# A two-layer network on eight cores: expert blocks, scan stage and weight precision rearranged

**Trace summary.** The page is one execution under the profiler, slowest core; times in us unless marked ns, Lnnn a source line. Parts: engine busy times, 40 slices in busy tenths (PEclk is TensorE's granted clock), DMA queues, the critical chain, the costliest instruction groups (busy, mean ns, idle before and its releaser), DMA issues. The chain is left out here.

```text
span 5132.2 us, 57175 instructions; the slowest of 8 cores (5038.6 to 5132.2 us)
## 1 busy us (share of the span) xinstructions
PE 3677.2 (72%) x20064; PEld 1788.5 (35%) x20064; DVE 2017.5 (39%) x2265; ACT 1396.7 (27%) x2300; POOL 919.0 (18%) x799
## 2 busy tenths in 40 slices
PE   4099889995256888898854199999992557676566
PEld 2044344442113555555532044444440223222222
DVE  4111111112438888988855111111113345555433
ACT  3011111110115343633313011111110013677610
POOL 0512222211224000400000522222213120000011
PEclk8599999997557999999976599999996568888877
DMA  8799999984312444444443799999976230000112
GB/s 257 163 186 192 187 185 179 193 173 147 89 68 76 134 138 138 131 137 140 137 160 126 163 189 191 191 192 193 194 151 198 110 79 16 5 5 6 40 59 70
DMA packets 222962, 691.45 MB, mean 135 GB/s; under 512 B 25937, under 2 KB 45617, under 8 KB 222172
## 3 DMA queue, kind: packets, MB, share of 16 engines
q0 software_dynamic: 94272, 323.58, 35.5%
q1 hardware_dynamic: 126108, 355.82, 20.9%
q10 hardware_dynamic: 2304, 8.39, 0.5%
HBM read 794.29 MB, written 148.03 MB: 184 GB/s over the span
## 5 line engine op out<-in xcount | busy, mean ns | idle before, releaser
L488 PE MATMUL me_pm<-me_xT,me_w 128*128 128x512 bf16 x3840 | 878.2, 391 | 150.9 <-ACT me_h L517 68.3
L502 PE MATMUL me_po<-me_w,me_h 128*128 128x512 bf16 x3840 | 860.9, 381 | 47.9 <-issue 29.1
L517 ACT ACTIVATE me_h<-me_pm,me_b 128x512 bf16<-128x512 f32 x480 | 324.5, 687 | 1515.5 <-PE me_pm L488 1370.3
L488 PEld LDWEIGHTS me_pm<-me_xT,me_w 128*128 128x128 bf16 x3840 | 381.9, 100 | 642.3 <-issue 220.4
L888 PE MATMUL mb_py<-mb_s,mb_dg 128*128 128x512 f32 x1024 | 507.2, 618 | 129.1 <-DVE mb_s L934 121.0
L529 DVE COPY me_xT<-me_ptr 128x1024 bf16<-128x1024 bf16 x120 | 82.4, 687 | 1198.3 <-PE me_ptr L474 1000.3
L502 PEld LDWEIGHTS me_po<-me_w,me_h 128*128 128x128 bf16 x3840 | 370.3, 98 | 491.4 <-issue 75.1
L912 PEld LDWEIGHTS mb_pu<-mb_mt,mb_zh 128*128 128x128 bf16 x6144 | 355.8, 99 | 249.2 <-issue 248.9
L912 PE MATMUL mb_pu<-mb_mt,mb_zh 128*128 128x128 bf16 x6144 | 390.8, 221 | 61.7 <-DVE mb_s L945 32.1
L934 DVE TENSOR_TENSOR mb_s<-mb_s,mb_cbc 128x1024 f32<-128x1024 f32 x256 | 378.2, 1477 | 134.8 <-DMA mb_cbc<-c_scr 113.4
L546 DVE TENSOR_TENSOR me_y<-me_po,me_b 128x512 f32<-128x512 f32 x240 | 164.6, 690 | 674.9 <-PE me_po L502 541.2
(11 more groups left out here) (193 smaller groups left out, 3010.5 us busy)
## 6 DMA issues: line engine op xcount, KB each, us to landing
mb_cbc<-c_scr SPq DMA_DIRECT2D x256, 512.0 KB, 3.9
yslots<-me_y SPq DMA_DIRECT2D x120, 512.0 KB
x_scr<-x_sb SPq DMA_DIRECT2D x64, 512.0 KB, 2.6
me_x<-xslots SPq DMA_DIRECT2D x30, 1024.0 KB
x_sb<-x_scr SPq DMA_DIRECT2D x48, 512.0 KB, 4.9
xslots<-mf_zero SPq DMA_DIRECT2D x1, 15360.0 KB, 54.4
x_sb<-x_in SPq DMA_DIRECT2D x1, 8192.0 KB, 29.4
y_scr<-mb_y SPq DMA_DIRECT2D x16, 512.0 KB, 5.4
```

Source lines behind the costliest of these rows:

```text
L488: i = e.matmul(pm[nh % 3][:], w1[b % 2][:, fc * DHID + hc * 128:fc * DHID + hc * 128 + 128], xT[b % 2][:, sl(fc, BS)], start=(fc == 0), st ...
L502: i = e.matmul(po[no % 3][:], h[:, hc * BS + tk * 128:hc * BS + tk * 128 + 128], w2[b % 2][:, hc * D + half * 512:hc * D + half * 512 + 51 ...
L517: e.activation(out=h[:, sl(hc, BS)], in_=pm[nh % 3][:], func=AF.Relu, bias=b1[b % 2][:, hc:hc + 1]).then_inc(M.hf.up(), 1)
```

**Old kernel.**

- time, median of 3 runs: 5115.91 us (5061.8 to 5138.3)
- profiled execution, its own time: 5134.09 us
- its span (slowest core): 5132.2 us
- mean granted TensorE clock, by core: 0.839 to 0.862
- TensorE, VectorE, ScalarE, GpSimd busy: 3677.2, 2017.5, 1396.7, 919.0 us
- DMA queue q0 (GpSimd's), q1: 35.5%, 20.9% of 16 engines
- HBM read, written: 794.29 MB, 148.03 MB
- y products, first block of mixture 2 to the last of it: 2940 to 3877 us
- scans: about 1540 to 2642 us

**Reference program.**

```python
x = x + 0.5 * moe(layernorm(x))      # mixture 1
x = x + ssm(layernorm(x))            # scans
x = x + 0.5 * moe(layernorm(x))      # mixture 2, same weights
x = x + 0.5 * lora(layernorm(x))     # x @ (W + up_aux lora_up lora_down down_aux).T + b
x = x + attention(layernorm(x))
x = x + 0.5 * lora(layernorm(x))

def moe(x):     # 2048 rows a core, D = 1024, 8 experts, the best 2 of each row, hidden 2048
    cw = top-2 of softmax(x @ gate_W), normalised
    out = x + sum over e of cw[:, e:e+1] * (relu(x @ W1[e] + b1[e]) @ W2[e] + b2[e])

def ssm(x):     # 1024 channels, N = 16 states each
    Bm = x @ W_B.T + b_B;  Cm = x @ W_C.T + b_C;  Delta = softplus(x @ W_Delta.T + ...)
    A_bar = exp(A * Delta);  B_bar = 1/A * (A_bar - 1) * Bm
    state = state * A_bar + x * B_bar       # over 2048 positions
    y = sum over n of state * Cm
```

**Change tried.** Rows of C have three semaphores instead of one, and a load waits for its buffer alone. Blocks 0 to 7 belong to experts 0 to 7 and load by plain DMAs; only the overflow blocks gather by indices. W1 of block 0 is loaded in the front. During the scans GpSimd issues 64 transfers that write both weights to memory as bf16; mixture 2 reads these, in 18 blocks of 384 rows. The term B C / A is stored (B C, 16 x 2048) and applied in the addition stage after the scans, into which the preparation of the layer 1 weight, a stage of its own after mixture 2 before, is merged.

```diff
-NB, BS = 15, 512
+    r.bs, r.nb = bs, (2 * S - 8) // bs + 8
+    r.first = m.sb("me_w1", [128, NC * DHID], BF16)
+def of_expert(wr, k):
+    return wr.rearrange("(cc q) h -> q cc h", q=NE * 128)[k * 128:(k + 1) * 128]
...
 # mixture front, GpSimd
+            e.dma_start(r.first.rearrange("p (cc h) -> p cc h", h=DHID), of_expert(r.w1, 0)).then_inc(M.pre.up(16), 16)
...
 # experts, GpSimd
-                for j in range(8):
-                    e.indirect_dma_start(w1[k][:, sl(j, DHID)], None, st.W1r, rows(j)).then_inc(w1s[k].up(16), 16)
+                if 1 <= b < 8:
+                    e.dma_start(w1[k].rearrange("p (cc h) -> p cc h", h=DHID), of_expert(r.w1, b)).then_inc(w1s[k].up(16), 16)
...
+                if b < 8:
+                    e.dma_start(w2[k].rearrange("p (cc h) -> p cc h", h=DHID), of_expert(r.w2, b)).then_inc(w2s[k].up(16), 16)
...
+                else:
+                    for j in range(8):
+                        e.indirect_dma_start(w2[k][:, sl(j, DHID)], None, r.w2, rows(j)).then_inc(w2s[k].up(16), 16)
...
 # stage before the scans: x is stored at once; TensorE, VectorE and GpSimd lose gterm, gmul and the subtraction
-            for t in range(NT):
-                e.wait_ge(M.gm.h, M.gm.at(t + 1))
-                e.tensor_tensor(out=xs(t), in0=xs(t), in1=tmp[t % 2][:], op=ALU.subtract).then_inc(M.xsub.up(), 1)
...
+            e.dma_start(st.x_scr.rearrange("(n p) d -> p n d", p=128),
+                        c.x.rearrange("p (n d) -> p n d", d=D)).then_inc(M.xst.up(16), 16)
...
+                e.dma_start(st.cb_scr[:, sl(G, 512)], cb[G % 2][:]).then_inc(M.cbst.up(16), 16)
...
 # scans
-                if j:
-                    e.wait_ge(M.cld.h, M.cld.at(16 * j))
                 if j >= 3:
                     e.wait_ge(M.pc.h, M.pc.at(j - 2))
                 e.dma_start(cbc[j % 3][:], bass.AP(tensor=st.c_scr.tensor, offset=n * S + h * HT,
-                                                   ap=[[0, 128], [1, HT]])).then_inc(M.cld.up(16), 16)
+                                                   ap=[[0, 128], [1, HT]])).then_inc(cl[j % 3].up(16), 16)
...
+            def convert(i):
+                e.wait_ge(M.scan.h, M.scan.at(4 * i + 1))
+                src, dst = ((st.W1r, st.W1b), (st.W2r, st.W2b))[i % 2]
+                e.dma_start(dst[sl(i // 2, 256), :], src[sl(i // 2, 256), :]).then_inc(M.cv.up(16), 16)
...
 # addition stage: loads of x and y two in flight; WT in four parts; per tile
+            def token_tile(t):
...
+                e.tensor_tensor(out=tmp[t % 2][:], in0=g.zh[:, sl(t, D)], in1=pgt[t % 2][:], op=ALU.mult).then_inc(M.gm.up(), 1)
...
+                e.tensor_tensor(out=xs, in0=xs, in1=yb[t % 4][:], op=ALU.add).then_inc(M.add.up(), 1)
...
+                e.tensor_tensor(out=xs, in0=xs, in1=tmp[t % 2][:], op=ALU.subtract).then_inc(M.add.up(), 1)
...
 # build_nc
-        stage_mamba_add(nc, c, st, MB)
-        r = moe_mem(c)
+        stage_mamba_add(nc, c, st, MB, g, LP)
+        r = moe_mem(c, 384, st.W1b, st.W2b)
...
-        stage_l1ffn_prep(nc, c, st, LP)
```

More of the change, by code:

```diff
@@ L338, in _ @@
             total = w[1].rearrange("p (e i) -> p e i", i=NT)[:, :, NT - 1]
-            e.tensor_scalar(out=n8[0][:], in0=total, scalar1=0.0, scalar2=None, op0=ALU.is_gt).then_inc(own.up(), 1)
-            for k in range(1, 4):
+            e.tensor_scalar(out=n8[0][:], in0=total, scalar1=float(BS), scalar2=None, op0=ALU.is_gt).then_inc(own.up(), 1)
+            for k in range(2, -(-S // BS)):
                 done()
@@ L403, in stage_moe_experts @@
     m.hi = SB_HI
-    w1 = [m.sb("me_w1", [128, NC * DHID], BF16) for _ in range(2)]
+    BS, NB = r.bs, r.nb
+    NK = BS // 128
+    w1 = [r.first, m.sb("me_w1", [128, NC * DHID], BF16)]
     w2 = [m.sb("me_w2", [128, 16 * D], BF16) for _ in range(2)]
@@ L407, in stage_moe_experts @@
     b2 = [m.sb("me_b2", [128, D], F32) for _ in range(2)]
-    xin = [m.sb("me_x", [128, 4 * D], BF16) for _ in range(2)]
+    xin = [m.sb("me_x", [128, NK * D], BF16) for _ in range(2)]
     xT = [m.sb("me_xT", [128, NC * BS], BF16) for _ in range(2)]
@@ L412, in stage_moe_experts @@
     w1s, w2s, b1s, xs_ = (M.w1a, M.w1b), (M.w2a, M.w2b), (M.b1a, M.b1b), (M.xa, M.xb)
+    w1n, w2n = [0] * NB, [0] * NB
+    for b in range(NB):
+        w1n[b] = (w1n[b - 2] if b >= 2 else 0) + (0 if b == 0 else 16 if b < 8 else 128)
+        w2n[b] = (w2n[b - 2] if b >= 2 else 0) + (32 if b < 8 else 144)
     with ExitStack() as ex, nc.Block() as block:
@@ L428, in _ @@
                     e.wait_ge(M.hf.h, M.hf.at(16 * (b - 1)))
-                for j in range(8):
-                    e.indirect_dma_start(w1[k][:, sl(j, DHID)], None, st.W1r, rows(j)).then_inc(w1s[k].up(16), 16)
-                e.indirect_dma_start(b1[k][:], None, st.b1r, rows(0)).then_inc(b1s[k].up(16), 16)
-                if b >= 2:
[L433 to L438, removed]
+                if 1 <= b < 8:
+                    e.dma_start(w1[k].rearrange("p (cc h) -> p cc h", h=DHID), of_expert(r.w1, b)).then_inc(w1s[k].up(16), 16)
+                if b < 8:
+                    e.dma_start(b1[k][:], st.b1r[sl(b, 128), :]).then_inc(b1s[k].up(16), 16)
+                else:
+                    for j in range(8):
+                        e.indirect_dma_start(w1[k][:, sl(j, DHID)], None, r.w1, rows(j)).then_inc(w1s[k].up(16), 16)
+                    e.indirect_dma_start(b1[k][:], None, st.b1r, rows(0)).then_inc(b1s[k].up(16), 16)
+                if b >= 2:
+                    e.wait_ge(M.of.h, M.of.at(2 * NK * (b - 1)))
+                    e.wait_ge(M.ye.h, M.ye.at(2 * NK * (b - 1)))
+                if b < 8:
+                    e.dma_start(w2[k].rearrange("p (cc h) -> p cc h", h=DHID), of_expert(r.w2, b)).then_inc(w2s[k].up(16), 16)
+                    e.dma_start(b2[k][:], bass.AP(tensor=st.ffn_b2.tensor, offset=b * D,
+                                                  ap=[[0, 128], [1, D]])).then_inc(w2s[k].up(16), 16)
+                else:
+                    for j in range(8):
+                        e.indirect_dma_start(w2[k][:, sl(j, DHID)], None, r.w2, rows(j)).then_inc(w2s[k].up(16), 16)
+                    e.indirect_dma_start(b2[k][:], None, st.ffn_b2,
+                                         bass.IndirectOffsetOnAxis(ap=r.eb[:, b - 8:b - 7], axis=0)
+                                         ).then_inc(w2s[k].up(16), 16)
         @block.sync
@@ L453, in _ @@
                     load(b + 2)
-                for tk in range(4):
+                for tk in range(NK):
                     e.wait_ge(M.ye.h, M.ye.at(2 * n + 2))
@@ L467, in turn @@
             def turn(b, k):
-                n = 4 * b + k
+                n = NK * b + k
                 if k == 0:
@@ L476, in turn @@
                 i.then_inc(M.xt.up(), 1)
-            for k in range(4):
+            for k in range(NK):
                 turn(0, k)
@@ L491, in _ @@
                     nh += 1
-                e.wait_ge(w2s[b % 2].h, w2s[b % 2].at(144 * (b // 2 + 1)))
-                for tk in range(4):
+                e.wait_ge(w2s[b % 2].h, w2s[b % 2].at(w2n[b]))
+                for tk in range(NK):
                     if b + 1 < NB:
@@ L679, in _ @@
                                 g.bpart[p][127:128, sl(G, 64)]).then_inc(M.bl.up(16), 16)
-                for t in range(4 * G, 4 * G + 4):
-                    e.wait_ge(M.xsub.h, M.xsub.at(t + 1))
-                    e.dma_start(st.x_scr[sl(t, TT), :], xs(t)).then_inc(M.xst.up(16), 16)
+                e.wait_ge(M.cb.h, M.cb.at(G + 1))
+                if G:
+                    e.wait_ge(M.cbst.h, M.cbst.at(16 * G))
+                e.dma_start(st.cb_scr[:, sl(G, 512)], cb[G % 2][:]).then_inc(M.cbst.up(16), 16)
+            e.wait_ge(M.cbst.h, M.cbst.at(64))
             e.wait_ge(M.cst.h, M.cst.at(64))
@@ L686, in _ @@
             e.wait_ge(M.bl.h, M.bl.at(16 * 12))
-            e.wait_ge(M.xst.h, M.xst.at(16 * NT))
+            e.wait_ge(M.xst.h, M.xst.at(16))
         @block.tensor
         def _(e):
[L691 to L701, removed]
             e.wait_ge(M.wld.h, M.wld.at(16))
@@ L965, in _ @@
                                 in1=emask[:, None, :].broadcast_to([24, 16, 8]), op=ALU.mult).then_inc(M.eb0.up(), 1)
-            for h in range(2):
-                for n in range(16):
-                    low_part(h, n)
+            def convert(i):
+                e.wait_ge(M.scan.h, M.scan.at(4 * i + 1))
+                src, dst = ((st.W1r, st.W1b), (st.W2r, st.W2b))[i % 2]
+                e.dma_start(dst[sl(i // 2, 256), :], src[sl(i // 2, 256), :]).then_inc(M.cv.up(16), 16)
+            for n in range(16):
+                low_part(0, n)
+            for i in range(28):
+                convert(i)
+            for n in range(16):
+                low_part(1, n)
+            for i in range(28, 64):
+                convert(i)
+            e.wait_ge(M.cv.h, M.cv.at(64 * 16))
         @block.scalar
@@ L1016, in _, with stage_mamba_add @@
             y_back(15)
```

(117 more changed lines are left out.)

126 lines of the change are left out of this document (64 added, 62 removed).

**Estimate beforehand.** It took TensorE to bound the expert stages, with DMA full beside it, and VectorE the scans. 125 + 60 + 75 + 75 + 48 - 10 = 373 us off 5116 gave 4743 us, range 4660 to 4860.

**Effect.** Slower: a run takes 3.9% more time than it did.

The changed kernel takes 5301.93 us (median of 4 runs, 5263.85 to 5397.45), the kernel before 5127.1 us beside it: slower. The ratio, 1.0394 (interval 1.0206 to 1.0581), is of the fast runs alone: in some executions the cores of one die show a lower granted clock and take longer, as in the one of 5397.45 us. The profiled execution took 5283.39 us, its span is 5281.8 us. Its slices are 132 us each; the scans are slices 10 to 21 and the start of 22.

A forecast was written before the change was run, and what follows sets the result against it.

The forecast's parts named there:

- the price of the conversion in the scans: Scans: three rows of C in flight remove 113.4 us of waiting; with some 200 MB of conversion beside, 75 us off.
- The strongest way to the other side: Scans: conversion delays rows of C, 256 steps each grow 1.8 us, other gains halved, near 5430 us; slower 0.02.
- The experts of mixture 2: Mixture 2 blocks: eighteen of 384 rows at 44.5 us, 801 us in place of 936, bf16 weights; 125 us off.
- The starts of both mixtures: Before each mixture's first product: W1 of block 0 comes during the front, the rest by plain transfers; 60 us off.
- The front before the scans: State-space front: the B C / A product leaves it, about 100 us for sixteen tiles; 75 us off.
- The preparation merged: Separate preparation of the layer 1 weight after mixture 2 moves inside the addition stage; 48 us off.
- The addition stage: After the scans: the moved B C / A work returns here beside the stage's loads; 10 us back, an estimate.

The follow-up runs named there:

- wide readings: Changed kernel, conversion kept, loads of rows of C replaced by 128 different rows of x (4853.28 us) or by sixteen rows of x 496 KB apart (4862.4 us).

**Why the prediction was wrong.**

The forecast was 373 us faster; measured was 4% slower (5127 to 5302 us). The main cause: the 64 transfers that turn the weights into bf16 run beside the broadcasts of rows of C, and each broadcast reads one 4 KB stretch of memory 128 times. With both, VectorE waited 614 us for C in place of 113, and the scan stage grew from 1110 to 1585 us. With the conversion left out the scans took 1031 us; with the conversion kept and the rows replaced by sixteen that lie 496 KB apart (same bytes, same buffers), 1159 us. So it takes both: the conversion, and rows that come from a narrow stretch.

- **The step that failed** was the price of the conversion in the scans. The forecast said that three rows of C in flight take away the 113 us of waiting, and that some 200 MB of conversion in the same stretch, with little slack of TensorE, leave 75 us of it: some 38 us for the conversion. Measured: it costs 554 us (1585 us with it, 1031 without), and the stage got 475 us longer. The first half is true (without the conversion the scans are 80 us shorter than before, 105 us in a second kernel without it). The forecast does not work the 38 us out from any row. The DMA share of 0.40 in the scans of the kernel before looks like room, but it belongs to one row in flight, whose 3.9 us from issue to landing fill about the 3.7 us that VectorE works in a step (955 us in 256 steps). Three in flight and no conversion raised the share to 0.75 at 142 GB/s (130 before) in one kernel and 0.82 at 139 in the other. The same packets took the DMA engines longer: 0.23 to 0.26 us each on the mean, 0.135 before. Beside the conversion they took 0.28 us, and the share was 0.90.
- **The strongest way to the other side** that the forecast named (the conversion's transfers delay the rows of C so much that three buffers do not cover them) was the right mechanism with nearly the right size: a growth of 1.8 us a step was named, and (1585 - 1110) / 256 is 1.86. A slower kernel got a chance of 2% all the same. The rival took every other gain as halved, which did not happen, so its 5430 us was above the 5302 measured.
- **The experts of mixture 2**, 125 us off: 101. Blocks of 384 rows took 45.4 us against 44.5 forecast. It needs the bf16 weights: with f32 in memory the same 18 blocks took 1083 us in place of 835, at a DMA share of 1.00.
- **The starts of both mixtures**, 60 us off: 98 (51 and 47); the first product follows the transposes at once. Without the conversion and with 512-row blocks of f32 weights in mixture 2 the gain there came back in its blocks (980 us against 936), at a DMA share of 0.95.
- **The front before the scans**, 75 us off: 86. **The preparation merged**, 48 us off: 50. **The addition stage**, 10 us back: 48. It goes at TensorE's pace, 5.7 us a tile at a granted clock of 0.50, with some 27 us before the first tile; the forecast set the moved work beside the loads of the stage and left TensorE out.
- Not forecast: the experts and sum of mixture 1, 38 us off; no run here takes this apart.

So the terms other than the scans came to 287 us of 298 forecast, or 325 with the one that was not forecast. Their sum is nearer than its parts: 98 for 60 at the starts and 48 for 10 in the addition stage cancel, which is luck. Without conversion and with 512-row blocks the kernel took 4885 us, against 5135 us of the kernel before beside it.

The Trainium skill ("Trainium Kernel Development and Optimization", Key Constraints) says that DMAs of all issuing queues run on the same 16 engines and interleave. The trace agrees: rows of C, issued by SyncE, land in 17.7 us beside transfers that GpSimd issued, and in 9.2 us without them.

What stays open: why reading from a narrow stretch takes the DMA engines longer, whether its width or the step of 8 KB between its rows matters, whether it is the conversion's reads or its writes that disturb it, and whether the cores disturb each other there. All runs had eight cores at work. The wide readings were not run without the conversion.

**What to carry to other kernels.**

A low DMA share in a stage whose transfers go one at a time says nothing about room: look at the landing time against the length of the step, and measure the stage with several in flight, before work is put beside it. GB/s did not warn here either: 130 with one row in flight, 139 to 142 with three and the engines nearly full. A row that is broadcast from memory again and again is not cheap traffic, even if it is only 4 KB: keep few such reads in stages that are to carry other transfers. Reading copies that are spread over memory may help, as the wide readings suggest, but no run here does it with the right rows. When a change trades one stage's time for another's (here 554 us in the scans for 248 us in the experts), measure both ends alone.

**What the runs showed of the hardware that was not expected.**

The DMA view of a stretch in the scans gives packets, MB and the share of 16 engines for queue q1, which holds the rows. Before (1600 to 2600 us), then the two kernels without the conversion and with three rows in flight (1450 to 2350 us; mixture 2 in blocks of 512 rows, then of 384), then the changed kernel (1500 to 2900 us), then 128 different rows of x with the conversion (1450 to 2350 us); the last two with queue q0, which holds the conversion:

```profile
q1 hardware_dynamic: 49511, 134.59, 41.7%
```

```profile
q1 hardware_dynamic: 49204, 133.53, 79.0%
```

```profile
q1 hardware_dynamic: 48444, 130.74, 85.8%
```

```profile
q1 hardware_dynamic: 48411, 130.61, 59.8%
q0 software_dynamic: 2787, 60.82, 32.9%
```

```profile
q1 hardware_dynamic: 42939, 117.24, 43.2%
q0 software_dynamic: 2519, 54.76, 39.9%
```

Share times 16 times the stretch, over packets, is the mean engine time of one: 0.135 us with one row in flight, 0.231 and 0.255 with three, 0.277 beside the conversion, but 0.145 beside the same conversion when the rows differ. A packet of the conversion takes longer too beside the narrow reads: 2.64 us against 2.28. So the share says for how long the engines are taken, not what they move: 0.90 at 133 GB/s in the scans of the changed kernel, 0.80 at 183 GB/s with 128 different rows:

```profile
1377.00:2521.00 1144.00, 933.98 (x7806) 590.05 (x7803) 936.24 (x512) 488.04 (x920) 159.24 (x125) 0.94 0.80 183
```

The Trainium skill ("DMA: Bandwidth & Descriptors", Latency and other measured facts) reports that the rate of copies depends on how far apart in memory the rows of a tile lie, and falls at 2, 4 and 8 MiB; it gives aliasing of memory channels as an inference that is not verified. The runs here show a dependence at the other end, for rows that coincide or lie 8 KB apart; whether it has the same cause they do not show.
